# Value biases added as transposed heads leave PSUM, one row broadcast, and one LayerNorm moved to VectorE in a four-stage graph network

**Profiler page.** The page is one execution under the profiler, slowest core; times in us unless marked ns, Lnnn a source line. Parts: engine busy times, 40 slices in busy tenths (PEclk is TensorE's granted clock), DMA queues, the critical chain, the costliest instruction groups (busy, mean ns, idle before and its releaser), DMA issues.

```text
span 228.4 us, 5901 instructions; the slowest of 8 cores (226.6 to 228.4 us)
## 1 busy us (share of the span) xinstructions
PE 217.5 (95%) x2048; PEld 206.6 (90%) x2048; DVE 181.3 (79%) x700; ACT 172.1 (75%) x438; POOL 125.7 (55%) x123
## 2 busy tenths in 40 slices
PE   7899999999999899999999999999999989999990
PEld 6798999899999899999999999899899879998980
DVE  2669899997787542882495579999999999989995
ACT  2558999999999889468668855997896998454630
POOL 2237767889784767525338811471625163768712
PEclk9999999999999999999999999999999999999997
DMA  4761842402121002010000500010000000000014
GB/s 116 230 139 50 180 146 82 123 10 68 49 70 46 3 9 87 0 50 0 0 3 0 114 26 3 3 46 3 0 3 1 3 1 3 1 3 0 0 49 138
DMA packets 10686, 10.61 MB, mean 46 GB/s; under 512 B 801, under 2 KB 10529, under 8 KB 10530
## 3 DMA queue, kind: packets, MB, share of 16 engines
q1 hardware_dynamic: 10658, 10.24, 16.5%
HBM read 9.19 MB, written 1.05 MB: 45 GB/s over the span
## 4 chain that ended last, share of the span: by engine, by line
PE 43%; ACT 28%; DVE 20%; issue 5%; DMA 2%; POOL 1%; DVEq 0%; SPq 0%; POOLq 0%
PE bank L842 20%; ACT e L1104 9%; PE bank L991 8%; PE bank L1021 4%; ACT p L1109 3%; PE bank L932 3%; DVE p L1168 2%; DVE stats L1211 2%; DVE bank L1172 2%; PE bank L892 2%; DVE xn L1266 2%; PE bank L1007 2%; ACT w_w L1057 2%; DVE xn L1237 2%; DVE xT L1168 2%
## 5 line engine op out<-in xcount | busy, mean ns | idle before, releaser
L1172 DVE CUSTOM_DVE_ANT_0 bank<-bank,bias 128x128 f32<-128x128 f32 x152 | 39.0, 320 | 13.4 <-PE bank L1007 11.6
L1104 ACT ACTIVATE e<-bank,neg_max 128x128 f32<-128x128 f32 x128 | 37.3, 421 | 4.4 <-DVE neg_max L1172 4.4
L785 POOL TENSOR_TENSOR rstd<-var_eps,minus_half 128x2 f32<-128x2 f32 (+1 forms) x26 | 17.9, 688 | 40.2 <-DVE var_eps L1218 39.4
L842 PE MATMUL bank<-xT,w_w 128*128 128x256 f32 x240 | 35.7, 288 | 0.1
L842 PEld LDWEIGHTS bank<-xT,w_w 128*128 128x128 f32 x240 | 30.8, 189 | 0.6 <-ACT xT L1072 0.3
L804 POOL TENSOR_TENSOR x<-x,rows_all 128x512 f32<-128x512 f32 x16 | 20.8, 1303 | 16.3 <-PE bank L932 16.2
L842 PE MATMUL bank<-w_o,xT 128*128 128x256 f32 x192 | 29.5, 290 | 0.0
L991 PE MATMUL bank<-w_w,hT 128*128 128x256 f32 x192 | 28.6, 288 | 0.0
L842 PEld LDWEIGHTS bank<-w_o,xT 128*128 128x128 f32 x192 | 24.9, 189 | 0.3 <-issue 0.2
L842 PE MATMUL bank<-xT,w_q 128*128 128x256 f32 x144 | 25.0, 292 | 0.2 <-DVE xn L1168 0.2
L991 PEld LDWEIGHTS bank<-w_w,hT 128*128 128x128 f32 x192 | 24.5, 189 | 0.2
(11 more groups left out here) (98 smaller groups left out, 540.1 us busy)
## 6 DMA issues: line engine op xcount, KB each, us to landing
stage<-in_L_gnn_w SPq DMA_DIRECT2D x8, 256.0 KB, 3.2
rows_all<-in_rows SPq DMA_DIRECT2D x1, 1280.0 KB, 10.5
x<-in_x SPq DMA_DIRECT2D x3, 256.0 KB, 6.0
out<-x SPq DMA_DIRECT2D x3, 256.0 KB, 2.7
adj<-in_adj SPq DMA_DIRECT2D x4, 128.0 KB, 5.6
stage<-in_L_gnn_WcT SPq DMA_DIRECT2D x2, 256.0 KB, 2.8
stage<-in_L_gnn_Wo SPq DMA_DIRECT2D x2, 256.0 KB, 2.7
x<-in_x SPq DMA_DIRECT2D x2, 128.0 KB, 3.0
```

The source lines that it names most:

```text
L785: nc.gpsimd.tensor_tensor(rstd[s][:, g], var_eps[s][:, g], minus_half[:, g], ALU.pow).then_inc(rstd_ready.sem, 1)
L842: last = mm(dst, *pair, start=n == m == c == 0, stop=n == len(PAIRS) - 1 and c == C - 1, skip_group_check=True)
L1104: last = activation(e[:, item(s, l, i) % E_RING, g, :], by_block(u)[:, g], ACT.Exp, scale=-1.0, bias=neg_max[turn(s, l)][:, b, n:n + 1])
L1172: return V.tensor_tensor_reduce(out=scores, in0=scores, in1=mask, op0=ALU.add, op1=ALU.min, scale=-scale, scalar=least, accum_out=neg)
```

**Starting point.**

| what | value |
|---|---|
| time, median of 3 runs | 229.78 us (229.47 to 229.81) |
| the profiled execution | 230.39 us, span 228.4 us on its slowest core |
| busy: TensorE / VectorE / ScalarE / GpSimd | 217.5 / 181.3 / 172.1 / 125.7 us |
| granted TensorE clock, share of full speed | 0.991 to 0.998 over the cores |
| broadcast of the rows | 1280 KB, 10.5 us from issue to landing |
| VectorE centre (L1223), rescale (L1228), 128x256 | 480 and 476 ns each |
| VectorE apply (L1237), 128x256 | 485 ns each |
| VectorE low part out of PSUM (L1168), 128x512 | 685 ns each |
| VectorE scalar_tensor_tensor out of PSUM (L1279), 128x256 | 478 ns each |
| GpSimd gain and shift of stage 3 (L791, L792), 128x512 | 1288 and 1271 ns each |

**Reference program.**

```python
# x: 64 graphs x 128 nodes x 256, adj: 64 x 128 x 128
def stage0(x, adj):                      # 8 heads of 32, then an MLP
    nx = LN(x, ln1_g, ln1_b)
    q, k, v = heads(nx @ wq + bq), heads(nx @ wk + bk), heads(nx @ wv + bv)
    a = softmax(q @ k.T / sqrt(32) + where(adj > 0, 0.1 * adj * adj, -inf))
    x1 = x + (merge(a @ v) @ wo + bo)
    return x1 + gelu(LN(x1, ln2_g, ln2_b) @ w1 + b1) @ w2 + b2
def stage12(x, adj):                     # two layers of one masked head of 128
    for l in (0, 1):
        a = masked_softmax((x @ Wq[l].T + bq[l]) @ (x @ Wk[l].T + bk[l]).T / sqrt(128))
        x = LN(x + (a @ x) @ Wc[l].T, ln_g[l], ln_b[l])
    return x
def stage3(x, adj):                      # 8 heads again, with bq, bk, bv, bo
    a = masked_softmax(heads(x @ Wq + bq) @ heads(x @ Wk + bk).T / sqrt(32))
    return LN(x + merge(a @ heads(x @ Wv + bv)) @ Wo + bo, gamma, beta)
def stage4(x, adj):                      # one head of 256
    a = masked_softmax((x @ Wq) @ (x @ Wk).T / 16)
    return LN(x + (a @ (x @ Wv)) @ Wo + bo, gamma, beta)
```

**Patch.**

- The two folds, their copies and their row loads go. `T_hi` of `0a` and `3a` becomes two activations with `bv` as bias, `T_lo` two VectorE operations that add `bv` and subtract the high part; `add_row` adds plain `bo`.
- All 12 rows come in one broadcast, which now stands ahead of three of the four loads of w1, where it stood behind them; the weights of q and k of stage 0 are loaded behind stream 1's x, where they stood ahead of it.
- Stream 3's LayerNorm of stage 3 is done by `centre` and `rescale` on VectorE (two each) in place of `apply` on VectorE and `affine` on GpSimd; the other streams keep theirs.
- The lists of all engines are new, the durations that the program assumes for the changed steps too, and the moment from which filler products are counted in the second way goes from 7000 to 9500.

```diff
 CONSTS = 4
 RESCALED = (1, 2, 4)
+ALSO_RESCALED = {(3, 3)}
 STAGES = 4
 APART = {("0", 0), (4, STREAMS - 1)}
 HALVED = ("k", "q", "v", "o", "h", "y", "qk", "u")
...
 DIRECT = {(0, "0")}
-FOLDED = {"o0": 0, "o3": 3}
+UNFOLDED = ("0a", "3a",)
 
 COLUMNS = (("ln1_g", "L0_gnn_ln1_g", C), ("ln1_b", "L0_gnn_ln1_b", C), ("ln2_g", "L0_gnn_ln2_g", C), ("ln2_b", "L0_gnn_ln2_b", C),
...
-WARMED, FILLER_WARM = 7000, 260
+WARMED, FILLER_WARM = 9500, 260
 QUEUED = 60
...
     "SP":
-        "load.0.0 load.0.0.1 w_load.1.0 load_cols.0.0 w_load.0.0 load.1.0 load_adj.0.0 load.2.0 w_load.2.0 load_rows.0.0 w_load.3.0 "
-        "w_load.4.0 load_adj.2.0 load.3.0 load_adj.1.0 w_load.4.2 w_load.4.3 w_load.4.1 load_rows.1.0 w_load.5.2 w_load.5.1 w_load.5.3 "
+        "load.0.0.1 load.0.0 load.1.0 load_cols.0.0 w_load.0.0 w_load.1.0 w_load.2.0 load.2.0 load_adj.0.0 w_load.4.0 w_load.3.0 load.3.0 "
+        "load_adj.1.0 load_adj.2.0 load_rows.0.0 load_adj.3.0 w_load.4.3 w_load.4.1 w_load.4.2 w_load.5.3 w_load.5.2 w_load.5.0 w_load.5.1 "
...
-        "T.0.0 q.0.0 k.0.0 k2.0.0 q2.0.0 T.1.0 S.0.0 S.0.0.1 S.0.0.2 S.0.0.3 T.2.0 fold.0.0 v.0.0 v2.0.0 k.1.0 q.1.0 k2.1.0 P.0.0 q2.1.0 "
+        "T.0.0 T.1.0 k.0.0 q.0.0 k2.0.0 q2.0.0 v.0.0 S.0.0 S.0.0.1 S.0.0.2 T.2.0 S.0.0.3 v2.0.0 v.1.0 q.1.0 k.2.0 k.1.0 v2.1.0 k2.1.0 P.0.0 "
...
+def rescaled(s, l):
+
+    return l in RESCALED or (s, l) in ALSO_RESCALED
+
+
...
-    for part in range(2):
-        op("load_rows", part, 0, 0)
+    op("load_rows", 0, 0, 0)
...
-            if JOBS[k][0] in FOLDED:
-                deps.append(("fold", 0, FOLDED[JOBS[k][0]], 0))
         op("w_load", j, c, part, *deps)
...
-        if name in FOLDED:
-            l = FOLDED[name]
-            op("fold_out", 0, l, 0, op("fold", 0, l, 0, *loads, consts, ("load_cols", 0, 0, 0), ("load_rows", 0, 0, 0)))
...
-        hi = op("T_hi", s, l, 0, t)
+        hi = op("T_hi", s, l, 0, t, ("load_cols", 0, 0, 0) if l in UNFOLDED else None)
...
-        if l in RESCALED:
-            centred = [op("centre", s, l, b, stats[b % len(stats)], ("load_rows", 1, 0, 0)) for b in range(B)]
+        if rescaled(s, l):
+            centred = [op("centre", s, l, b, stats[b % len(stats)], ("load_rows", 0, 0, 0)) for b in range(B)]
             return [op("rescale", s, l, b, rstd[b % len(rstd)], centred[b]) for b in range(B)]
         nx = [op("apply", s, l, g, rstd[g]) for g in graphs(s, l)]
-        return [op("affine", s, l, 0, *nx, ("load_rows", 1, 0, 0))] if l == 3 else nx
+        return [op("affine", s, l, 0, *nx, ("load_rows", 0, 0, 0))] if l == 3 else nx
...
-        row = op("add_row", s, "0", 0, *nx, ("fold_out", 0, 0, 0))
+        row = op("add_row", s, "0", 0, *nx, ("load_rows", 0, 0, 0))
...
-        row = op("add_row", s, 3, 0, ("T", s, 3, 0), ("fold_out", 0, 3, 0))
+        row = op("add_row", s, 3, 0, ("T", s, 3, 0), ("load_rows", 0, 0, 0))
...
-        own_rows = sb("own_rows", [P, FIRST_ROWS, D], F32)
...
-                    src = t["rows"][0:FIRST_ROWS, :] if s == 0 else t["rows"][FIRST_ROWS:len(ROWS), :]
-                    if s == 0:
-                        sp.dma_start(own_rows[0:1, :, :], src.unsqueeze(0)).then_inc(rows_in[0].sem, 16)
-                    else:
-                        sp.dma_start(rows_all[:, FIRST_ROWS:len(ROWS), :], src.unsqueeze(0).broadcast_to([P, src.shape[0], D])).then_inc(rows_in[1].sem, 16)
+                    sp.dma_start(rows_all[:, :, :], t["rows"].unsqueeze(0).broadcast_to([P, len(ROWS), D])).then_inc(rows_in.sem, 16)
...
-                    if l in ("0", 3):
-                        pool.wait_ge(*emptied(("fold", 0, int(l), 0)))
-                    elif first_of["add_row", l] == op:
-                        pool.wait_ge(rows_in[1].sem, 16)
+                    if first_of["add_row", l] == op:
+                        pool.wait_ge(rows_in.sem, 16)
                     row = rows[{"0": "bo0", "mid": "b2", 3: "bo3", 4: "bo4"}[l]]
...
-                elif name == "fold":
-
-                    j = JOB[f"o{l}"]
-                    pe.wait_ge(*w_in[slot_of[j, 0, 0]].at(("w_load", j, 0, 0)))
-                    pe.wait_ge(cols_in.sem, 16)
-                    pe.wait_ge(rows_in[0].sem, 16)
-                    enter(op)
-                    for c in range(C):
-                        mm(flat(op, D), cols[f"bv{l}"][:, c:c + 1].broadcast_to([P, P]), staged(j, 0)[:, c, :], start=c == 0, stop=False)
-
-                    last = mm(flat(op, D), ident[0:1, 0:1].broadcast_to([1, P]), own_rows[0:1, 1 if l else 0, :], start=False, stop=True)
...
+                    elif l in UNFOLDED:
+                        read(u)
+                        for c in range(C):
+                            last = activation(xT[s][:, 0, c], halves(u)[:, c], ACT.Identity, bias=cols[f"bv{l[0]}"][:, c:c + 1])
+                        last.then_inc(hi_taken.sem, 1)
...
-                elif name == "fold_out":
-                    row = rows[f"bo{l}"]
-                    filled_by(("fold", 0, l, 0))
-                    taken_by(("fold", 0, l, 0), V.tensor_copy(row, flat(("fold", 0, l, 0), D)))
+                                           op0=ALU.mult, op1=ALU.add).then_inc(rescale_ready.sem, 1)
...
+                    if l in UNFOLDED:
+                        dve.wait_ge(cols_in.sem, 16)
+                        for c in range(C):
+                            last = V.scalar_tensor_tensor(out=xT[s][:, 1, c], in0=halves(u)[:, c], scalar=cols[f"bv{l[0]}"][:, c:c + 1],
+                                                          in1=xT[s][:, 0, c].bitcast(F32), op0=ALU.add, op1=ALU.subtract)
+                        taken_by(u, last)
+                        continue
                     low(u, ("T_full" if l == 4 else "T_hi", s, l, 0), xT[s][:, 1], xT[s][:, 0].bitcast(F32))
```

More of the change, by code:

```diff
@@ L31 @@
 ALL_MASKED, LEAST = 1e27, 1e-30
-FIRST_ROWS = 2
 STEEP, BELOW = 1e28, -5e27
@@ L84 @@
            "store": (500, 2150)},
-    "PE": {"T": (436, 601), "k": (956, 1121), "q": (956, 1121), "v": (956, 1121), "S": (1050, 1200), "fold": (1290, 1460), "P": (436, 601), "O": (298, 463),
+    "PE": {"T": (436, 601), "k": (956, 1121), "q": (956, 1121), "v": (956, 1121), "S": (1050, 1200), "P": (436, 601), "O": (298, 463),
            "o": (956, 1121), "h": (956, 1121), "y": (956, 1121), "qk": (956, 1121), "S1": (444, 609), "P1": (218, 383),
@@ L91 @@
     "DVE": {"square": (370, 450), "floor": (220, 310), "bias": (370, 450), "edges": (220, 310), "stats": (1080, 1110), "T_lo": (600, 680), "v_rest": (602, 680), "mask": (980, 1110), "P_lo": (598, 677), "O_out": (534, 612), "o_add": (790, 870),
-            "y_add": (609, 692), "mask1": (457, 595), "p_inv": (90, 150), "rescale": (400, 480), "apply": (650, 730), "fold_out": (400, 480), "centre": (400, 480), "w_lo": (600, 682), "w_lo_dve": (600, 690)},
+            "y_add": (609, 692), "mask1": (457, 595), "p_inv": (90, 150), "rescale": (400, 480), "apply": (650, 730), "centre": (400, 480), "w_lo": (600, 682), "w_lo_dve": (600, 690)},
     "POOL": {"consts": (850, 980), "rstd": (720, 720), "affine": (2580, 2680), "add_row": (1240, 1300),
@@ L99 @@
 STEP_IN = {("T_full", "0"): (905, 1000), ("T_full", "0m"): (905, 1000), ("T_full", "0a"): (722, 825), ("T_full", "3a"): (722, 825),
-           ("T_hi", "0"): (524, 630), ("T_hi", "0m"): (524, 630), ("T_hi", "0a"): (524, 630), ("T_hi", "3a"): (524, 630), ("T_hi", 3): (524, 630),
+           ("T_hi", "0"): (524, 630), ("T_hi", "0m"): (524, 630), ("T_hi", "0a"): (905, 1000), ("T_lo", "0a"): (760, 840), ("T_hi", "3a"): (905, 1000), ("T_lo", "3a"): (760, 840), ("T_hi", 3): (524, 630),
            ("qk_out", 4): (490, 600),
@@ L108 @@
 MOVED = {"load": 900, "load_adj": 450, "load_cols": 200, "load_rows": 6000, "w_load": 900}
-MOVED_FIRST = {("load", 0): 1000, ("load", 1): 1400, ("load", 2): 1400, ("load_rows", 0): 100, ("w_load", JOB["k0"]): 1500, ("w_load", JOB["q0"]): 1500, ("w_load", JOB["w1"]): 1300}
+MOVED_FIRST = {("load", 0): 1000, ("load", 1): 1400, ("load", 2): 1400, ("w_load", JOB["k0"]): 1500, ("w_load", JOB["q0"]): 1500, ("w_load", JOB["w1"]): 1300}
 START, COLD = 730, 12500
@@ L125 @@
     "SP":
[4 rows of a table removed]
[4 rows of a table added]
     "PE":
[19 rows of a table removed]
-    "ACT":
[20 rows of a table removed]
-    "DVE":
[24 rows of a table removed]
-    "POOL":
[10 rows of a table removed]
[19 rows of a table added]
+    "ACT":
[20 rows of a table added]
+    "DVE":
[24 rows of a table added]
+    "POOL":
[10 rows of a table added]
 }
 TAKER = {"T": "T_lo", "k": "k_out", "q": "q_out", "v": "v_rest", "S": "exp", "P": "P_lo", "O": "O_out", "o": "o_add", "h": "gelu",
-         "qk": "qk_out", "S1": "exp1", "P1": "P1_out", "u": "u_out", "A": "o_add", "y": "y_add", "fold": "fold_out"}
+         "qk": "qk_out", "S1": "exp1", "P1": "P1_out", "u": "u_out", "A": "o_add", "y": "y_add"}
 def graphs(s, l):
@@ L339, in one_head @@
         A = [op("A", s, l, g, PT, u) for g in graphs(s, l)]
```

(28 more changed lines are left out.)

**Estimate beforehand.** The prediction took TensorE as the limit from 20 to about 200 us, with ScalarE, then VectorE nearly as full. Its terms, -2.4 + 1.7 - 0.3 + 0.4 = -0.6 us, gave 229.2 us, range 226.8 to 231.4.

**Effect.** The edit saved 0.62% of the run time.

The changed kernel took 227.89 us (median of six runs), the kernel before 229.63 us beside it. The ratio of the two is 0.9938 with a 95% interval of 0.9916 to 0.9959: 0.6% faster, 1.4 us, at least 0.9 and at most 1.9. The ratio is that of the means of the fast runs, and so it gives 1.4 us where the two medians, of which one includes a slow run of 250.93 us, differ by 1.7.

The account below looks back on a forecast made before the run.

Parts of the forecast that it names:

- the folds: Two TensorE folds, at 17.41 us and near 143 us: removal gains 0.8 and 1.6 us, together 2.4 us.
- the start: Weights of q and k behind stream 1's x cost stream 0 about 1 us, mostly won back: +0.4 us.
- the LayerNorm: Stream 3's GpSimd multiply and add, 2.6 us in line, end before stream 2's scores release the transpose: gain 0.3 us.
- The evictions and the low parts: Added ScalarE evictions 1.6 us, VectorE low parts and LayerNorm passes 1.8 us; about half of 3.4 us paid: +1.7 us.

**Why the forecast was right in time and wrong in its parts.**

**The forecast** was 229.2 us from a sum of -0.6 us; the kernel took 227.9 us, within the range of 226.8 to 231.4, and the direction was right. The sum's parts were not: the folds, the start and the LayerNorm were off by 1.4 to 2.4 us each, and the lists had no term. That these add up to near the measured -1.4 us is luck.

**The main cause.** The change is 1.4 us faster because operations and lists were changed together; neither makes it alone. The new operations in the lists of the kernel before took 1.06% more than that kernel, the new lists with the folds and whole evictions put back took 0.95% more, and both together 0.62% less. In the lists of before, taking the two folds out won nothing (ratio 1.0006); in the new lists putting them back costs 3.8 us by the trace, and putting stream 3's gain and shift back on GpSimd costs 2.3 us. So the new lists are what turns the freed time of TensorE and GpSimd into a shorter kernel, and the later start takes back about 2 us. Which of the many exchanges in the lists do it, from 29 us to 184 us, the runs don't say.

**The folds, -2.4 us forecast.** The step was: a product taken from an engine that is busy 99% of a stretch gives its time back. With the folds alone taken out the ratio to before was 1.0006 (0.9985 to 1.0027). A full engine in the busy column didn't mean that each product on it was on the path: the second fold, 1.6 us in line, lay where its successors waited for ScalarE's exponentials and VectorE's rescale anyway, and 0.5 us of it reached the next transpose. Those waits don't show before the fold is removed: TensorE's busy time and its idle column had nothing to tell of them. Put into the new lists, the folds delay what stands behind them by 1.1 and 2.7 us, so there their time does count, though part of this may be the places that I gave them. The forecast should have asked of the fold's successor when its other inputs came, not how full the engine was.

**A second loss behind the first.** With the folds out, VectorE's next operations moved against GpSimd's, and two of them came to lie 0.07 us behind the start of a GpSimd operation and waited for its end: 128x2 elements took 1.22 us, where 0.17 is usual, and half a rescale 1.49 us where 0.48 is usual. An exchange of two neighbours in VectorE's list took both waits away and gave back 0.8 us in the trace, though the whole time (0.9997, against 1.0006) can't be told apart. The Trainium skill, "SBUF — State Buffer", section "Who interferes with whom", says that VectorE and GpSimd share one pair of ports as an exclusive lock for a whole instruction; the trace agrees: the small operation ended 0.03 us behind the GpSimd one's end, the half rescale 0.28 us behind it. It also says that whichever issues first gets the lock. The records' starts don't tell this to the last nanoseconds: in the kernel before, the same inverse (the small operation and a reciprocal) began 4 to 7 ns behind the same GpSimd operation on all cores and took 0.36 us unheld; 62 to 87 ns behind, on all cores of three of the kernels with the lists of before, it took 1.41 to 1.44 us. The changed kernel isn't free of it either: there the small operation begins 0.65 us behind a GpSimd operation and takes 0.66 us on all eight cores.

**The evictions and the low parts, +1.7 us forecast with the LayerNorm's passes.** The step was: about half of the added 3.4 us of ScalarE and VectorE is paid. In the lists of before the biases at the evictions and low parts cost 0.7% over the kernel without folds, 1.6 us (0.9 to 2.3), where their share of the sum was 1.2, so the size was about right there; with the LayerNorm's passes as well the kernel is 1.0% above the one without folds, 2.3 us. In the new lists going back to whole evictions saved at most about 0.5 us by the traces. The cost belongs to the place too: ScalarE has 4.4 us more work in the changed kernel, of which 2.6 us aren't even the evictions but eleven table loads of 1.28 us where there were nine, and the kernel is still faster.

**Stream 3's LayerNorm, -0.3 us forecast.** The step was that the gain and shift on GpSimd end before stream 2's scores release the transpose, so taking them off gains next to nothing. That was read rightly from the kernel before (211.7 us against 213.04) and it was the wrong kernel to read. In the new lists stream 2's scores are 1.8 us earlier (208.8 against 210.6 us, medians over the cores), and the shift on GpSimd then is what ends last: with the two operations put back, TensorE idled 1.55 us for them and the kernel took 1.0% more, 2.3 us. So this term was mis-sized by 2 us. Of the 2.3 us 1.7 are the wait; on three cores, the slowest, the granted clock fell to half behind it and cost 1 us more.

**The start, +0.4 us forecast.** The step was: the weights of q and k come later and cost stream 0's first products about 1 us, won back by stream 1's earlier start. By stream 1's first scores the changed kernel is indeed 0.4 us behind (29.3 us against 28.9, medians over the cores), but that is luck, as the first fold, which the sum counts apart, has gone from this stretch too. The new lists with both folds in place are 2.0 us behind at the same scores (30.9 us). And the loss begins ahead of the weights: stream 0's first transpose, which reads only its x, starts at 7.5 us where it started at 5.5. The order of the loads alone wasn't run.

**The lists, nothing forecast.** I had priced the lists as if they only carried the other parts. With the same operations, old against new lists differ by 1.7%, 3.9 us, more than any other term. Part of that belongs to the places that I gave the new operations in the lists of before: the LayerNorm's passes alone lose 1.0 us in one place.

**What to carry to other kernels.**

On an engine that is busy all the time, price a removed operation by its successor's other inputs, in the trace around it; and price it again after the lists have been fitted to its absence, since the same 3.2 us of products were worth nothing in lists made for them and 3.8 us by the trace in lists made without. A wait that another operation covers today becomes the limit when that one moves by 2 us, so slack that was read from the kernel before tells little once the neighbours have moved. When small SBUF operations of VectorE suddenly take over a microsecond, look for a GpSimd operation that began just before. And one point of the timeline doesn't confirm a term where another term is paid as well: the start seemed right at 0.4 us, and cost 2.0.

**What the runs showed of the hardware.**

The granted clock of TensorE fell in the start of the changed kernel on some cores, and from 5 to 20 us on no core of the kernel before. From 10 to 15 us, core 4 of before and core 3 of the changed kernel (in the columns of the stretches above: the clock is the third number from the end):

```profile
10.00:15.00 5.00, 5.00 (x43) 5.00 (x42) 4.23 (x16) 1.26 (x4) 2.46 (x3) 1.00 0.64 132
```

```profile
10.00:15.00 5.00, 5.00 (x37) 4.88 (x36) 2.51 (x7) 4.27 (x9) 2.98 (x3) 0.81 0.61 113
```

The mean of 0.81 is a mixture of the full 2.4 GHz and the half level of 1.2 GHz, as two shorter stretches of the same core show:

```profile
9.00:10.00 1.00, 1.00 (x6) 0.86 (x5) 1.00 (x3) 0.57 (x2) 0.00 (x0) 0.50 0.52 161
12.00:13.00 1.00, 1.00 (x11) 1.00 (x10) 0.97 (x5) 1.00 (x3) 0.97 (x1) 1.00 0.70 168
```

From 5 to 10 us TensorE was busy 2.57 us on this core of the changed kernel, and 3.92 to 5.00 us on the cores of the kernel before. Between stream 0's first transpose and its scores the changed kernel has 10 fillers, the kernel before 28. The three cores on which the clock fell (0.74 to 0.81 in this stretch) reach stream 1's first scores at 29.5 to 30.3 us, the other five at 28.5 to 29.4. As the slowest core sets the time, this may cost the changed kernel up to about 1 us; it wasn't tried with more fillers. Two runs of the changed kernel without a trace point the same way: in those of 228.80 and 228.88 us the core with the lowest mean clock (0.977 and 0.986) is also the one with the longest span (227.0 and 226.1 us).
